# Attention of a transformer layer: q, k and v in 16-bit halves, scores as 64-row matmuls on alternate row halves, v in two parts instead of three

## The chip, the cores and the metric

The kernel runs on one core of a Trainium2 chip. The metric is the device time of one execution in microseconds. The engines are TensorE (PE in the rows; PEld are its weight loads), VectorE (DVE), ScalarE (ACT), GpSimd (POOL) and SyncE (SP), which issues most transfers. Each runs its own queue in order; semaphores join them.

## The reference

Sixteen sequences of 128 tokens, 256 hidden units, 8 query heads of 32 and one key/value head, an MLP of 1024; everything in 32-bit floats.

```python
def ada_rms(x, t, w, tw):
    n = x * rsqrt(mean(square(x), axis=-1, keepdims=True) + EPS)
    return n * (w * (1.0 + t @ tw.T))[:, None, :]

h = ada_rms(x, cond, ln1_w, ln1_tw)
q, k, v = heads(h @ Wq.T), heads(h @ Wk.T), heads(h @ Wv.T)
q, k = apply_rope(q, pos), apply_rope(k, pos)
scores = einsum('bkgsd,bktd->bkgst', q, k) / sqrt(32)
ctx = einsum('bkgst,bktd->bkgsd', softmax(scores), v)
x = x + ctx @ Wo.T
h = ada_rms(x, cond, ln2_w, ln2_tw)
return x + (silu(h @ Wg.T) * (h @ Wu.T)) @ Wd.T
```

## The kernel before

A sequence t fills the 128 partitions with its tokens. Matmuls need more precision than one pass of reduced 32-bit floats (`F32R`) gives, so each operand is split into a high and a low part, and `three_passes` (lines 622 to 624) forms high x high, high x low and low x high. In the rows, L622 to L624 are these passes, whatever they compute: `mlp_ps<-h_hi,wgu_hi` is the MLP's gate and up, `mlp_ps<-wd_hi,m_hi` its down projection, `bank_a<-wqkv_hi,h_hi` the projection to q, k, v, `bank_b<-wo_hi,cT_hi` the output projection. A name ahead of the comma is the moving operand.

Attention of one sequence:
- `square1`, `rstd1_of`, `norm1_high`, `norm1_low`: the norm. The factor `rstd1` (GpSimd: add eps, power -0.5) is multiplied in behind the projection, in `qkv_out` (v) and `rope` (q, k).
- `project_qkv` (PE), `qkv_out` (ACT, L418), `rope` (DVE), `rope_sum` (POOL).
- `qk_high` (ACT) and `qk_low` (POOL; `q_low` on DVE for the first two) write high and low parts of q and k, side by side, 32-bit. `turn_qk` (PE, L661 and L666) transposes them, two for k and four for q, with the identity as moving operand. `k_out` (ACT, L435, two instructions of 64 partitions) and `q_out` (L440) copy them out of PSUM. k goes into the block-diagonal tile `k_bd`, whose other half is zero, so that one matmul handles two heads.
- `scores` (PE, L682): eight matmuls with 128 rows and 256 columns, four for each half i of the heads.
- `row_max` (DVE, L918), `exps` (ACT, L446), `turn_probs` (PE, L690), `p_high` (ACT) and `p_low` (DVE) for the 16-bit parts of the transposed probabilities.
- `split_v` (POOL) makes three bf16 parts of v beside a column of ones. `context` (PE, L699): 16 matmuls of 97 columns. `context_sums` (DVE, L933, L934) adds the three parts and inverts the denominator, `normalise` (L942) multiplies.
- `turn_context`, `project_out`, `residual`, `norm2`, `turn_x2` follow.

The order of each engine's queue is written out by hand. After a start for sequences 0 to 3 (the calls at the end of each block), `schedule` runs `part` in a loop, two sequences g at a time, with the MLP of the pair before. On PE the attention steps stand between MLP pieces, counted out by `PIECES`. In the start, `first_warm` and `keep_warm` (L636, L629) are matmuls whose result nobody reads; `ada_scale` (L831) and `ada_of` (DVE, L1088) compute the conditioning factors, which `norm1_high` and `norm1_low` need.

## Time and profile before

| | us |
|---|---|
| median of 3 runs | 256.85 (255.57 to 257.86) |
| the profiled execution | 257.69 |
| its span | 255.9 |
| TensorE busy | 245.3 |
| VectorE busy | 181.2 |
| ScalarE busy | 168.8 |
| GpSimd busy | 124.3 |

The span runs from the first to the last instruction in the profile; the execution's time has 1.8 us more around it. Busy times are of this one execution. The ends of matmuls are modelled and overlap the next one, so a rate is read from the distance of starts, not from the length of a record.

### The profile page before, as it was taken

Reading aid. Unit: us, or ns where it says so; the run is one execution under the profiler, and the core shown is the slowest. Engines: PE = TensorE matmul, PEld = TensorE weight load, DVE = VectorE, ACT = ScalarE, POOL = GpSimd, SP = SyncE. Lnnn points to the kernel's source line nnn. Section 1 sums busy time; section 2 is a strip of 40 time slices with the busy share of each in tenths; the row PEclk is TensorE's granted clock in tenths of the full one; section 3 lists DMA queues with packets and bytes.
Section 4 is the critical chain, followed back from the end, with each engine's and each line's share of the span. In section 5 each row is a group of like instructions: output and inputs, shape, how many; then the busy total and the mean of one; then the engine's idle time right before and its main releaser. Section 6 shows DMA issues by size and latency. Waiting matters only on the chain.

```text
span 255.9 us, 6608 instructions
## 1 busy us (share of the span) xinstructions
PE 245.3 (96%) x2071; PEld 232.6 (91%) x2071; DVE 181.2 (71%) x429; ACT 168.8 (66%) x483; POOL 124.3 (49%) x223
## 2 busy tenths in 40 slices
PE   6999788999999999999999999999999999999995
PEld 2787567999999999999999999999999999999995
DVE  5589775687778778687759778678759767575352
ACT  3789796885856776677666785687656774652230
POOL 1356977179824655165714564364715661343140
PEclk9999997999999999999999999999999999999999
DMA  6894342000010000000010001000010001000101
GB/s 187 291 406 125 113 140 85 0 3 1 3 42 0 3 1 28 12 0 0 0 41 0 0 0 41 0 0 0 0 41 0 0 0 44 1 3 0 44 0 41
DMA packets 6399, 10.84 MB, mean 42 GB/s; under 512 B 1136, under 2 KB 2032, under 8 KB 6256
## 3 DMA queue, kind: packets, MB, share of 16 engines
q1 hardware_dynamic: 5952, 10.32, 11.6%
q10 hardware_dynamic: 432, 0.34, 0.5%
q8 instruction: 8, 0.13, 0.2%
q14 instruction: 7, 0.06, 0.1%
HBM read 8.55 MB, written 2.10 MB: 42 GB/s over the span
## 4 chain that ended last, share of the span: by engine, by line
PE 86%; DVE 5%; ACT 3%; issue 3%; DMA 1%; ACTq 0%
PE mlp_ps L622 18%; PE mlp_ps L623 17%; PE mlp_ps L624 17%; PE half_ps L682 5%; PE half_ps L690 5%; PE half_ps L699 4%; PE bank_b L666 2%; PE bank_a L622 2%; PE bank_a L623 2%; PE bank_a L624 2%; PE bank_a L661 2%; PE bank_b L622 2%; DMA lnw_sb<-in_ln_w_dram 1%; PE bank_a L711 1%; PE bank_b L623 1%
## 5 line engine op out<-in xcount | busy, mean ns | idle before, releaser
L622 PE MATMUL mlp_ps<-h_hi,wgu_hi 128*128 (+1 forms) x256 | 74.7, 292 | 0.0
L623 PE MATMUL mlp_ps<-h_lo,wgu_hi 128*128 (+1 forms) x256 | 71.9, 281 | 0.0
L624 PE MATMUL mlp_ps<-h_hi,wgu_lo 128*128 (+1 forms) x256 | 71.9, 281 | 0.0
L309 POOL TENSOR_TENSOR m_lo<-wgu_sb,m_hi 128x512 fp32r<-128x512 f32 x31 | 40.0, 1290 | 43.7 <-ACT m_hi L491 43.7
L622 PEld LDWEIGHTS mlp_ps<-h_hi,wgu_hi 128*128 128x128 f32 x256 | 48.6, 190 | 0.1
L623 PEld LDWEIGHTS mlp_ps<-h_lo,wgu_hi 128*128 128x128 f32 x256 | 48.6, 190 | 0.0
L624 PEld LDWEIGHTS mlp_ps<-h_hi,wgu_lo 128*128 128x128 f32 x256 | 48.3, 189 | 0.0
L983 DVE SCALAR_TENSOR_TENSOR wgu_sb<-wgu_sb,mlp_ps 128x512 f32<-128x512 f32 x32 | 22.0, 687 | 32.9 <-ACT wgu_sb L486 32.9
L446 ACT ACTIVATE probs<-half_ps,minus_max 128x128 f32<-128x128 f32 x120 | 34.4, 379 | 13.4 <-DVE minus_max L918 13.4
L622 PE MATMUL mlp_ps<-wd_hi,m_hi 128*128 128x256 f32 x128 | 38.3, 299 | 0.0
L623 PE MATMUL mlp_ps<-wd_lo,m_hi 128*128 128x256 f32 x128 | 36.1, 282 | 0.0
L624 PE MATMUL mlp_ps<-wd_hi,m_lo 128*128 128x256 f32 x128 | 35.9, 281 | 0.0
L491 ACT ACTIVATE m_hi<-wgu_sb 128x512 fp32r<-128x512 f32 x32 | 20.3, 636 | 11.7 <-DVE wgu_sb L990 11.6
L486 ACT ACTIVATE wgu_sb<-mlp_ps 128x512 f32<-128x512 f32 x32 | 19.2, 601 | 11.6 <-PE mlp_ps L624 11.0
L303 POOL TENSOR_TENSOR var<-ms,eps 128x1 f32<-128x1 f32 x16 | 3.0, 190 | 45.4 <-ACT junk L465 45.4
L624 PEld LDWEIGHTS mlp_ps<-wd_hi,m_lo 128*128 128x128 f32 x128 | 24.2, 189 | 0.0
L623 PEld LDWEIGHTS mlp_ps<-wd_lo,m_hi 128*128 128x128 f32 x128 | 24.2, 189 | 0.0
L622 PEld LDWEIGHTS mlp_ps<-wd_hi,m_hi 128*128 128x128 f32 x128 | 24.0, 188 | 0.1
L924 DVE SCALAR_TENSOR_TENSOR pT_lo<-half_ps,pT_hi 128x512 f16<-128x512 f32 x30 | 19.3, 684 | 5.8 <-ACT pT_hi L453 5.8
L990 DVE SCALAR_TENSOR_TENSOR wgu_sb<-wgu_sb,mlp_ps 128x512 f32<-128x512 f32 x32 | 21.9, 685 | 0.9
L453 ACT ACTIVATE pT_hi<-half_ps 128x512 f16<-128x512 f32 x30 | 16.5, 601 | 9.1 <-PE half_ps L690 9.1
L918 DVE TENSOR_REDUCE minus_max<-half_ps 128x4 f32<-128x512 f32 x30 | 19.3, 683 | 0.7 <-PE half_ps L682 0.6
(143 smaller groups left out, 586.0 us busy)
## 6 DMA issues: line engine op xcount, KB each, us to landing
wgu_sb<-in_wgu_dram SPq DMA_DIRECT2D x2, 1024.0 KB, 7.3
xT_sb<-in_xT_dram SPq DMA_DIRECT2D x7, 256.0 KB, 3.0
x_sb<-in_x_dram SPq DMA_DIRECT2D x7, 256.0 KB, 3.1
out_dram<-x_sb SPq DMA_DIRECT2D x7, 256.0 KB, 2.0
wd_sb<-in_wd_dram SPq DMA_DIRECT2D x1, 1024.0 KB, 10.4
tw_sb<-in_tw_dram SPq DMA_DIRECT2D x2, 256.0 KB, 3.7
wqkv_sb<-in_wqkv_dram ACTq DMA_DIRECT2D x1, 320.0 KB, 3.4
x_sb<-in_x_dram SPq DMA_DIRECT2D x2, 128.0 KB, 3.3
```

The source lines that it names most:

```text
L309: nc.gpsimd.tensor_tensor(m_lo[:, 2 * q:2 * q + 2], act_m[q % 2], m_hi[:, 2 * q:2 * q + 2].bitcast(F32), ALU.subtract).then_inc(m_lo_done, 1)
L446: e = nc.scalar.activation(probs[:, h], head_bank(t, i)[:, (h % HH) * S:(h % HH + 1) * S], ACT.Exp, bias=minus_max[:, h:h + 1])
L453: nc.scalar.activation(pT_hi[:, HH * i:HH * i + HH], head_bank(t, i).rearrange("p (h t) -> p h t", t=S), ACT.Copy, scale=P_SCALE).then_inc ...
L486: nc.scalar.activation(th, mlp_ps[:, k:k + 2, 0], ACT.Tanh, scale=0.5).then_inc(tanh_done, 1)
L491: nc.scalar.activation(m_hi[:, 2 * q:2 * q + 2], act_m[q % 2], ACT.Copy).then_inc(m_hi_done, 1)
L622: nc.tensor.matmul(out_ap, a_hi, b_hi, start=first, stop=False)
L623: nc.tensor.matmul(out_ap, a_hi, b_lo, start=False, stop=False)
L624: return nc.tensor.matmul(out_ap, a_lo, b_hi, start=False, stop=last)
L918: nc.vector.tensor_reduce(minus_max[:, half], head_bank(t, i).rearrange("p (h t) -> p h t", t=S), AX.X, ALU.max, negate=True).then_inc(max ...
L924: nc.vector.scalar_tensor_tensor(pT_lo[:, half], head_bank(t, i).rearrange("p (h t) -> p h t", t=S), P_SCALE, pT_hi[:, half], ALU.mult, AL ...
L983: nc.vector.scalar_tensor_tensor(sg, th, 1.0, mlp_ps[:, k:k + 2, 0], ALU.add, ALU.mult).then_inc(gate_done, 1)
L990: nc.vector.scalar_tensor_tensor(act_m[q % 2], sg, 0.5, mlp_ps[:, k:k + 2, 1], ALU.mult, ALU.mult).then_inc(m_done, 1)
```

## The change

All q, k and v values are now scaled by a bound that keeps them inside the range of 16-bit floats, and the scale is taken out again in the softmax and the context.

- **The bound.** `qkv_weight_norms` (ACT) squares and sums the projection weights, `bound_terms` (DVE) multiplies by the squared conditioning factors, `bound_sum` (PE) sums over partitions with a tile of ones, `unscales` (DVE) takes the maximum. `scales` and `v_unscales` (POOL) form its powers -0.5 and +0.5. `rstd1_of` multiplies by the first.
- **q and k** are split into two `F16` parts, and transposed with a 16-bit identity (`ident_half` makes it). A 64-row block holds the high and low part of one head, blocks 0 and 1 are heads r and r + 4. k's tile has five slots, high and low in turn, so that two transposes give (high, low) and (low, high). `k_bd` and its zeros go; `k_out` is one instruction.
- **Scores**: sixteen matmuls of 64 rows and 128 columns, alternately on rows 0 to 63 into one bank and rows 64 to 127 into the other. Both banks' waits stand before the first.
- **Maxima**: `row_max` reduces to `raw_max` and a second instruction multiplies by `unscale`; `exps` scales by it too.
- **v** has two 16-bit parts; the context matmuls have 65 columns, the sums 256 values; `normalise` multiplies by two factors.

```diff
-VW = 3 * HD + 1
+VW = 2 * HD + 1
...
+BOUND_SCALE = 2 * HID * 2.0**-30
+BOUND_MIN = 1e-30
...
-                wait(pool, var1_done, t + 1)
-                nc.gpsimd.tensor_tensor(rstd1[:, s:s + 1], var1[:, s:s + 1], minus_half[:], ALU.pow).then_inc(rstd1_done, 1)
+                wait(pool, var1_done, 2 * t + 1)
+                nc.gpsimd.tensor_tensor(raw_rstd1[:, s:s + 1], var1[:, s:s + 1], minus_half[:], ALU.pow).then_inc(var1_done, 1)
+                wait(pool, var1_done, 2 * t + 2)
+                if isinstance(t, int) and t == 0:
+                    pool.wait_ge(qkv_scale_done, 1)
+                nc.gpsimd.tensor_tensor(rstd1[:, s:s + 1], raw_rstd1[:, s:s + 1], qkv_scale[:], ALU.mult).then_inc(rstd1_done, 1)
...
-                nc.gpsimd.tensor_tensor(v_rest[:], v, parts[:, 0:HD], ALU.subtract).then_inc(v_step, 1)
...
-                nc.gpsimd.tensor_tensor(parts[:, 2 * HD:3 * HD], v_rest[:], parts[:, HD:2 * HD],
-                                        ALU.subtract).then_inc(v_done, 1)
+                wait(pool, v_step, t + 1)
+                nc.gpsimd.tensor_tensor(parts[:, HD:2 * HD], v, parts[:, 0:HD], ALU.subtract).then_inc(v_done, 1)
...
-                nc.gpsimd.tensor_tensor(k_hl[:, 1], roped[:, NQ:NQ + 1].broadcast_to([P, 4, HD]), k_hl[:, 0].bitcast(F32),
+                nc.gpsimd.tensor_tensor(k_hl[:, 1:4:2], roped[:, NQ:NQ + 1].broadcast_to([P, 2, HD]), k_hl[:, 0:3:2],
...
-                for i in range(2):
-                    rows = slice(64 * i, 64 * i + 64)
-                    k = nc.scalar.activation(k_bd[rows, :, i], qkv_bank(t)[rows, 0:2 * S].rearrange("p (l t) -> p l t", l=2), ACT.Copy)
-                k.then_inc(k_ready, 1)
+                nc.scalar.activation(k_st[:], turned16(qkv_bank(t))[:, 0:2], ACT.Copy).then_inc(k_ready, 1)
...
-                                             bias=minus_max[:, h:h + 1])
+                                             bias=minus_max[:, h:h + 1], scale=unscale[:])
...
+            def qkv_weight_norms():
+                act.wait_ge(qkv_w_hi, 1)
+                for c in range(C):
+                    norm = nc.scalar.activation(w_junk[:], wqkv_hi[:, c].bitcast(F32), ACT.Square, accum_out=w_norm[:, c:c + 1])
...
             qkv_weight_high()
+            qkv_weight_norms()
...
-                    mm = nc.tensor.transpose(qkv_bank(t)[:, i * S:(i + 1) * S],
-                                             k_hl[:, i].rearrange("p r d -> p (r d)").bitcast(F32), ident_sb[:])
+                    mm = nc.tensor.transpose(turned16(qkv_bank(t))[:, i],
+                                             k_hl[:, i:i + 4].rearrange("p r d -> p (r d)"), ident16[:])
...
-                for i in range(2):
-                    if not second(t):
-                        wait(pe, ctx_done, i + 1 if isinstance(t, int) and t == 2 else 2 * (t - 1) + i + 1)
-                    for a in range(2):
-                        for l in range(2):
-                            mm = nc.tensor.matmul(head_bank(t, i)[:, a * 2 * S:(a + 1) * 2 * S], q_st[:, 2 * i + a],
-                                                  k_bd[:, l].rearrange("p h t -> p (h t)"), start=(l == 0), stop=(l == 1))
-                    mm.then_inc(scores_mm, 1)
+                if not second(t):
+                    wait(pe, ctx_done, 2 if isinstance(t, int) and t == 2 else 2 * t)
+                for r in range(HH):
+                    for l in range(2):
+                        for i in range(2):
+                            rows = slice(64 * i, 64 * i + 64)
+                            mm = nc.tensor.matmul(head_bank(t, i)[:, r * S:(r + 1) * S], q_st[rows, r], k_st[rows, l],
+                                                  start=(l == 0), stop=(l == 1))
+                            if r == HH - 1 and l == 1:
+                                mm.then_inc(scores_mm, 1)
...
+            def bound_sum():
+                pe.wait_ge(bound_in, 1)
+                for c in range(C):
+                    mm = nc.tensor.matmul(half_ps[1][:, 4 * C * B:4 * C * B + B], ones[:], w_bound[:, c], start=(c == 0), stop=(c == C - 1))
+                mm.then_inc(bound_mm, 1)
...
-                nc.vector.tensor_reduce(minus_max[:, half], head_bank(t, i).rearrange("p (h t) -> p h t", t=S), AX.X, ALU.max,
-                                        negate=True).then_inc(max_done, 1)
+                nc.vector.tensor_reduce(raw_max[:, half], head_bank(t, i).rearrange("p (h t) -> p h t", t=S), AX.X, ALU.max,
+                                        negate=True).then_inc(raw_max_done, 1)
+                wait(dve, raw_max_done, 2 * t + i + 1)
+                nc.vector.tensor_scalar(minus_max[:, half], raw_max[:, half], unscale[:], None, ALU.mult).then_inc(max_done, 1)
...
-                nc.vector.tensor_tensor(ctx_n[:, half], ctx_sum[:, half], rden_of(t, i).unsqueeze(2).broadcast_to([P, HH, HD]),
-                                        ALU.mult).then_inc(ctx_done, 1)
+                nc.vector.scalar_tensor_tensor(ctx_n[:, half], ctx_sum[:, half], v_unscale[:],
+                                               rden_of(t, i).unsqueeze(2).broadcast_to([P, HH, HD]), ALU.mult, ALU.mult).then_inc(ctx_done, 1)
...
             rope_angles()
             ada_of(0)
+            bound_terms()
             qkv_weight_low()
+            unscales()
+            ident_half()
             norm1_low(0, 0)
```

The following rows are TensorE's queue at the start of the program, before (the warm-ups are `mlp_ps<-pT_hi`, the conditioning factors `half_ps<-cond_sb,tw_sb`).

```order
L636 MATMUL mlp_ps<-pT_hi 128x512 x7
L831 MATMUL half_ps<-cond_sb,tw_sb 128x16 x4
L636 MATMUL mlp_ps<-pT_hi 128x512 x6
L622 MATMUL bank_a<-wqkv_hi,h_hi 128x320
L623 MATMUL bank_a<-wqkv_lo,h_hi 128x320
```

And with the change:

```order
L673 MATMUL mlp_ps<-pT_hi 128x512 x7
L870 MATMUL half_ps<-cond_sb,tw_sb 128x16 x4
L879 MATMUL half_ps<-w_bound,ones 128x16 x2
L673 MATMUL mlp_ps<-pT_hi 128x512 x6
L659 MATMUL bank_a<-wqkv_hi,h_hi 128x320
L660 MATMUL bank_a<-wqkv_lo,h_hi 128x320
```

The two matmuls of `bound_sum` now stand ahead of the second group of warm-ups.

DVE's queue in the loop, between the low part of the context (`cT_lo`) and the residual (`x_sb`), before; `wgu_sb` are the MLP's gate and `h_lo` the low part of the norm:

```order
L947 TENSOR_TENSOR cT_lo<-bank_a,cT_hi 128x256
L990 SCALAR_TENSOR_TENSOR wgu_sb<-wgu_sb,mlp_ps 128x512
L882 SCALAR_TENSOR_TENSOR h_lo<-xT_sb,ada,h_hi 128x128 x2
L918 TENSOR_REDUCE minus_max<-half_ps 128x4 x2
L952 TENSOR_TENSOR x_sb<-x_sb,bank_b 128x256
```

And with the change:

```order
L998 TENSOR_TENSOR cT_lo<-bank_a,cT_hi 128x256
L1041 SCALAR_TENSOR_TENSOR wgu_sb<-wgu_sb,mlp_ps 128x512
L929 SCALAR_TENSOR_TENSOR h_lo<-xT_sb,ada,h_hi 128x128 x2
L965 TENSOR_REDUCE raw_max<-half_ps 128x4
L968 TENSOR_SCALAR minus_max<-raw_max,unscale 128x4
L965 TENSOR_REDUCE raw_max<-half_ps 128x4
L968 TENSOR_SCALAR minus_max<-raw_max,unscale 128x4
L1003 TENSOR_TENSOR x_sb<-x_sb,bank_b 128x256
```

Each maximum is followed by its rescale, and the residual comes two instructions later.

## Rows read from the trace of the kernel before

**Rows 1.** The page, part 1: busy us, share of the span, instructions

```profile
PE 245.3 (96%) x2071; PEld 232.6 (91%) x2071; DVE 181.2 (71%) x429; ACT 168.8 (66%) x483; POOL 124.3 (49%) x223
```

**Rows 2.** Busy times by stretch, their sum over 60 to 220 us

```profile
sum 160.00, PE 158.68 PEld 156.15 DVE 120.94 ACT 110.25 POOL 80.21; mean PE 39.67 PEld 39.04 DVE 30.23 ACT 27.56 POOL 20.05
```

**Rows 3.** Who waited for whom, 60 to 220 us: total us, times, longest

```profile
PE half_ps L682 <- issue: 1.0, 6, 0.2
```

**Rows 4.** The chain of waits, 144 to 173 us: start, length, what

```profile
144.49 0.95 PE half_ps L682 x8
...
153.86 0.71 PE half_ps L699 x16
...
154.57 0.19 PE mlp_ps L622
...
155.35 0.22 PE bank_a L661 x2
...
155.57 0.44 PE bank_b L666 x4
...
157.01 0.17 issue
```

**Rows 5.** TensorE matmuls in order of time: start, length, what

```profile
148.29 0.28 PE L622 MATMUL mlp_ps<-wd_hi,m_hi 128*128 128x256 f32 x1
148.41 0.29 PE L623 MATMUL mlp_ps<-wd_lo,m_hi 128*128 128x256 f32 x1
...
153.75 0.21 PE L699 MATMUL half_ps<-v_parts,pT_lo 128*128 128x97 bf16 x1
...
154.36 0.21 PE L699 MATMUL half_ps<-v_parts,pT_lo 128*128 128x97 bf16 x1
```

**Rows 6.** Weight load and matmul behind a wait at 40 us

```profile
39.88 0.10 PEld L699 LDWEIGHTS half_ps<-v_parts,pT_hi 128*128 128x128 f16 x1 [1.40 <-issue]
...
39.91 0.20 PE L699 MATMUL half_ps<-v_parts,pT_hi 128*128 128x97 bf16 x1 [1.19 <-DVE pT_lo L924]
```

**Rows 7.** The start: the chain of waits, then DVE and ACT timelines

```profile
5.54 1.89 PE half_ps L831 x8
...
7.43 2.56 PE mlp_ps L636 x6
...
12.66 0.27 PE mlp_ps L623
...
18.76 0.15 PE bank_a L624
...
7.53 0.38 DVE L1088 TENSOR_SCALAR ada<-half_ps,lnw_sb 128x16 f32<-128x16 f32 x2 [1.35 <-PE half_ps L831]
...
11.63 0.29 ACT L418 ACTIVATE v_sb<-bank_a,rstd 128x32 f32<-128x32 f32 x1 [0.53 <-PE bank_a L624]
```

**Rows 8.** Timelines of ACT, then PE, then DVE, in the loop

```profile
149.21 1.17 ACT L446 ACTIVATE probs<-half_ps,minus_max 128x128 f32<-128x128 f32 x4
...
155.69 0.77 ACT L435 ACTIVATE k_bd<-bank_a 64x256 fp32r<-64x256 f32 x2 [1.29 <-PE bank_a L661]
...
156.48 0.60 ACT L440 ACTIVATE q_st<-bank_b 128x512 fp32r<-128x512 f32 x1
...
151.17 1.04 PE L690 MATMUL half_ps<-ident_sb,probs 128*128 128x128 f32 x8
...
168.71 0.21 PE L699 MATMUL half_ps<-v_parts,pT_hi 128*128 128x97 bf16 x1
...
167.64 1.28 DVE L924 SCALAR_TENSOR_TENSOR pT_lo<-half_ps,pT_hi 128x512 f16<-128x512 f32 x2
```

**Rows 9.** Busy times and granted clock of the stretch 40 to 45 us

```profile
40.00:45.00 5.00, 5.00 (x39) 4.61 (x39) 2.38 (x8) 2.54 (x9) 2.92 (x9) 0.66 0.16 54
```

**Rows 10.** Instruction groups of DVE: busy us, mean ns, idle before

```profile
L934 DVE TENSOR_REDUCE ctx_sum<-half_ps 128x128 f32<-128x384 f32 x30 | 15.8, 526 | 0.0
...
L933 DVE RECIPROCAL half_ps<-half_ps 128x4 f32<-128x4 f32 x30 | 5.6, 187 | 5.7 <-PE half_ps L699 5.6
```

97 lines of the change are left out of this document (67 added, 30 removed).

## The prediction, made before the changed kernel was run

> **What bounds the kernel now.** I read the page's first part, then the busy times by stretch, the list of waits, and the chain of waits. TensorE (PE) is busy 245.3 of the 255.9 us [rows 1]. In the 160 us from 60 to 220 us it is busy 158.7 us, VectorE (DVE) 120.9, ScalarE (ACT) 110.3, GpSimd (POOL) 80.2 [rows 2]: there TensorE sets the pace, and the one wait of it that comes back is ahead of the scores, six times, 1.0 us in all [rows 3]. The chain runs from one TensorE group to the next; what a group takes of the chain is its price, since nothing lies beside it [rows 4]: the scores of one sequence 0.95 us, the 16 context matmuls 0.71 us and then a first MLP matmul of 0.19 us (against 0.12 for the plain step, [rows 5]), the turning of k and q 0.22 + 0.44 = 0.66 us, and 0.17 us of "issue" ahead of one score group in two. Whatever shortens a TensorE group after 40 us comes off the end, as long as no other engine becomes late. The MLP matmuls and the output and qkv projections aren't touched. Before 40 us a chain through all engines decides.
>
> **Rate of the matmuls.** Two matmuls of 256 columns start 0.12 us apart; the context's, of 97 columns, make 14 steps from 153.75 to 154.36 us, 0.0436 each [rows 5]. A column thus costs 0.45 to 0.47 ns, the lower figure from many steps. By it I estimate 128 columns at 0.057 us and 65 columns at 0.029 us.
>
> **Turning k and q (six transposes).** Now 0.66 us for six of 32-bit data, 0.11 each, twice what 128 columns should cost; I read this as the pace of the 4-byte weight loads. With 16-bit tiles they should no longer set it; the nearest row is the context's 16-bit load, of which one is hidden every 0.0436 us [rows 5]. So 6 x 0.057 = 0.34 us. But the first 32-bit load behind a short 16-bit matmul is only partly hidden, as behind the context now (0.19 instead of 0.12 us, [rows 4]); behind 57 ns matmuls I put it at 0.05. New price 0.39, saving 0.27 us. Bounds: 0 (16-bit transposes no faster) to 0.32.
>
> **Scores.** Eight matmuls of 256 columns become sixteen of 128 columns, in pairs that use upper and lower 64 rows of the array and write different banks. No row of this trace has a 64-row matmul. If a pair runs side by side, 8 x 0.057 = 0.46, plus 0.05 for the 32-bit load behind it: saving 0.44 us. If none overlaps, 16 x 0.057 + 0.05 = 0.96 us: nothing saved. I take the first, because the two matmuls share neither rows nor bank and each pair's two loads cost at most 0.03 us each: in the one place where a 16-bit load stands bare, the matmul starts 0.03 us after it (39.88 to 39.91 us, [rows 6]). The trace shows that TensorE starts a matmul while the last is still in the array (a record lasts 0.28 us, starts are 0.12 us apart, [rows 5]).
>
> The Trainium skill (TensorEngine Tiling (Array Packing), Key Properties) has a rule for each side: tiles execute weight loads and matmuls in parallel, and changing the tiling mode drains the engine. No run here shows either yet. By the first the scores save their 0.44 us; by the second each sequence pays twice for an emptied array, which is my first rival.
>
> **Context.** Sixteen matmuls of 97 columns become 65. By the column rate 16 x 0.029 = 0.46 us; but one load and one matmul must then pass every 0.029 us, and the bare load took 0.03 us [rows 6]. I take 0.031: 0.50 us + 0.08 of exposed 32-bit load = 0.58, against 0.71 + 0.07 now, saving 0.19-0.20 us. Bounds: 0 (loads hold the pace at 0.0436) to 0.24.
>
> **The sum after 40 us.** Turning and scores of sequences 3 to 15, 13 times: 13 x 0.27 = 3.5 and 13 x 0.44 = 5.7 us. Context of sequences 2 to 15: 14 x 0.19 = 2.6 us. Together 11.8 us.
>
> **What the other engines do with it.** ScalarE's copy of k: two instructions, together 0.77 us from 155.69, then q's copy of 0.60 us, and the scores start at 157.18 behind it [rows 8]. One instruction of 128x256 has as many elements a lane as one of the two has now, 0.38, and saves the other. TensorE meanwhile comes to the scores 0.27 us sooner, so the wait of 0.17 us of "issue" shrinks to about 0.07: gains 0.1 us in one sequence of two, 0.6 us in all. Behind the scores DVE now does two small rescales of the maxima, 128x4, each on the path of the exponentials. The nearest row is the reciprocal of 128x4 at 0.19 us [rows 10]; I take 0.2 with its wait. Queued behind it on DVE: the second maximum, the residual and the gate of the MLP. In one sequence of two the exponentials end at 150.38 us (149.21 + 1.17), and the transposes that wait for them start at 151.17, 0.8 us later [rows 8]; the shorter scores take 0.44 of that and the rescale 0.2, so 0.15 us is left, just enough; in the other sequence of the pair ScalarE ends 2 us ahead. DVE gains 0.4 us for the rescales and some 0.1 for the normalise, now with two factors, and loses 2 x 0.13 from sums over 256 instead of 384 values (0.526 us now, [rows 10]): net +0.3 us, where it idles 39 of 160 us [rows 2]. The second context half may now arrive before its low part of the probabilities is written (the last write ends at 168.92 us, 0.2 us after the group's start at 168.71 [rows 8], while the first half shrinks from 0.34 to 0.25 us): 0.07 us in one of two, 0.5 us in all, which eats the gain at the scores. GpSimd loses two v steps and gains one multiplication; it idles half the time [rows 2]. Net of this paragraph: 0, between +1.5 (slack used up) and -1.
>
> **The start.** The added bound stands between the first conditioning matmuls and the warm-up matmuls on TensorE's queue. DVE's ada ends at 7.91 us [rows 7]; two terms of the same small size end near 8.3; bound_sum is four records (the eight of ada took 1.89 us, so 0.95); the six warm-ups (2.56 us) then end near 11.8 instead of 9.99 (7.43 + 2.56) [rows 7]. That is +1.85 us for the first projection. Part of it falls where the clock has already risen (320 columns take 0.27 us at 12.66 us and 0.15 at 18.76, [rows 7]), so +1.65 for the projection's end, on which v's copy at 11.63 waits [rows 7]. ScalarE's two squares of weights, with their readout about 1.3 us, lie in the idle time before x arrives. I estimate DVE's low weights, bound and h_lo done by 11.4 us and GpSimd's scale factors by 11.7, both under cover of TensorE's 11.8; without that cover they would cost nearly the same, 1.7. Given back: 0.12 by the smaller low part of k, 0.27 turning, 0.38 k's copy: +0.9 at the first scores, +1.1 with the rescale. From there to 40 us the chain passes twice through sums (-0.13 each) and once more through turning and k's copy (-0.6), and through one or two rescales: **+0.7 us**. Bounds: 0 to +2.
>
> **The clock.** From 40 to 45 us the granted clock is 0.66 [rows 9]: part of this stretch ran at 1.2 GHz, after a stretch in which TensorE waited (a wait of 1.19 us stands before the context at 39.91, [rows 6]). It costs 1.7 us now (3.4 us at half speed). With a longer start this may vanish or come twice: +-1.7 us, centre 0.
>
> **Result.** -11.8 + 0 + 0.7 = -11.1 us: the span 255.9 becomes 244.8. The profiled execution took 257.69 us, 1.8 us around its span, and would take 246.6. The median of the three runs is 0.84 us lower, 256.85, so the forecast for the median is **245.8 us**.
>
> **Rivals.**
> - *A drain at each change between full-height and 64-row matmuls.* For it: a matmul's record outlasts the next start by 0.16 us [rows 5], the part of the array's depth that is hidden now; if the array must be empty before the row split changes, that is laid bare twice a sequence, 26 x 0.16 = 4.2 us. Against it: nothing in this trace. 250.0 us, chance 0.18. This is also what the skill's rule on changing the mode would make of it.
> - *The pairs don't run side by side* (the change doesn't do what it says): the scores save nothing, 5.7 us back, 251.5 us. For it: the loads and matmuls alternate one by one on one queue. Against: disjoint rows and banks. Chance 0.11.
> - *The exponentials become late*: if the rescale costs 0.4 instead of 0.2, or DVE reaches the maxima later because the gate stands ahead of them, the transposes of probabilities wait 0.3 us in one of two sequences, and the q copy holds the scores by another 0.1: 7 x 0.4 = 2.8 us. 248.6 us, chance 0.10.
> - *Slower than before:* no overlap, and each change of the row split costs more than the depth. Without overlap 5.4 us are left of the gain; 26 changes eat that at 0.21 us each, and the kernel is over 1% slower from 0.31 us each (8.0 us). At 0.35 it gives 260.5 us. For it: an entry into another kind of matmul has a price now too, 0.07 us behind the context [rows 4]. Against it: 0.35 is over twice the depth. Chance 0.03; another 0.02 lies within 1%.
>
> **How the numbers follow.** The forecast's case has 0.56. Its own bounds, clock 1.7, context and waits 1, start 1.3, give 243.2 to 248.5. The drain and no-overlap cases reach to 250 and 251.5. A range from 243.2 to 251.2 holds about 0.93 of the forecast's case, most of the drain and late-exponential cases and half of the no-overlap case, 0.52 + 0.15 + 0.09 + 0.05 = 0.81. A measurement of this kernel can tell about 1%, 2.6 us, from no change. Faster by over 1%: all but the last case, 0.95. Within 1%: 0.02. Slower: 0.03.
>
> **What the changed profile would show.** Turning: 0.34 us on the chain instead of 0.66. Scores: pairs of records with nearly the same start, a group of 0.45 us; a drain would show as a first score matmul, and a first MLP matmul behind, that starts 0.16 us or more late. Context: starts 0.029 to 0.031 us apart. A pair of sequences takes 1.8 us less. The first qkv projection starts near 11.8 us. TensorE stays at 98% busy or more between 60 and 220 us; if it falls under 96%, the third rival is right. The prediction fails if score pairs start 0.057 us apart, or if ScalarE or DVE stand on the chain in the loop.

## The result: 0.8% faster, where 4.3% was forecast

The changed kernel takes 255.79 us (median of 20 runs, 253.96 to 257.27). The kernel before, run beside it, takes 257.61 us (20 runs, 255.57 to 258.59). The ratio is 0.9922, 95% interval [0.9898, 0.9945]. The forecast was 245.8 us with a range of 243.2 to 251.2: its sign was right, its size was not, and the time lies outside the range.

The profiled execution of the changed kernel took 253.96 us with a span of 252.2 us, against 255.9 before. First the busy times (us, share of the span, instructions):

```profile
PE 234.6 (93%) x2203; PEld 217.3 (86%) x2203; DVE 186.8 (74%) x468; ACT 171.0 (68%) x471; POOL 116.0 (46%) x208
```

TensorE lost 10.7 us of work against [rows 1], close to the 11.8 us that the forecast took off, but the span lost only 3.7. So most of the saved work turned into waiting. ScalarE was to lose the second copy of k, and yet it is busy 2.2 us longer. The same windows as in [rows 2] (the columns are the stretch, its length, the busy time and count of PE, PEld, DVE, ACT and POOL, the granted clock, the DMA share and GB/s):

```profile
60.00:220.00 160.00, 157.16 (x1562) 150.82 (x1561) 127.03 (x311) 114.43 (x322) 76.27 (x141) 1.00 0.03 10
```

VectorE has 6.1 us and ScalarE 4.2 us more in these 160 us. The list of waits in the same stretch, which held one wait of TensorE that came back before [rows 3], names a new one, for the exponentials (the total is in us, then times and the longest):

```profile
PE half_ps L729 <- ACT probs L472: 2.0, 6, 0.7
```

Two groups of instructions explain it. The rows give ScalarE's exponentials of before, then of after, then VectorE's new rescale (count, busy us, mean ns, idle before):

```profile
L446 ACT ACTIVATE probs<-half_ps,minus_max 128x128 f32<-128x128 f32 x120 | 34.4, 379 | 13.4 <-DVE minus_max L918 13.4
```

```profile
L472 ACT ACTIVATE probs<-half_ps,minus_max,unscale 128x128 f32<-128x128 f32 x120 | 45.2, 466 | 21.9 <-DVE minus_max L968 21.9
...
L968 DVE TENSOR_SCALAR minus_max<-raw_max,unscale 128x4 f32<-128x4 f32 x32 | 13.5, 423 | 1.1
```

Each exponential now reads its scale from a column of SBUF (`scale=unscale[:]`) besides its bias, and takes 87 ns more, 128 times. The rescale takes 423 ns on average, twice the 0.2 us of the forecast.

**Steady rate.** From the turning of the probabilities of sequence 6 to that of sequence 14, two sequences took 28.24 us before and take 27.19 us now: 1.05 us less, where 1.8 was forecast. This is a quarter of the time between these two turnings (eight sequences), the steadiest part of the program, and I call it "the pair" below. **The start.** The turning of the third sequence's probabilities begins at 37.13 us before and 39.63 after, 2.5 us later: the first projection starts 0.9 us later (9.43 and 10.34), and the way from there takes 29.3 us instead of 27.7. The conditioning matmuls in the chain of waits of the changed kernel (start, length, what; 1.89 us before [rows 7]):

```profile
5.57 1.08 PE half_ps L870 x8
```

From the last sequence's turning to the end both take 34.2 us.

**TensorE's groups in the loop.** TensorE in order of time (start, length, what):

```profile
140.10 0.19 PE L738 MATMUL half_ps<-v_parts,pT_lo 128*128 128x65 f16 x1
140.22 0.19 PE L738 MATMUL half_ps<-v_parts,pT_hi 128*128 128x65 f16 x1
...
141.26 0.29 PE L698 MATMUL bank_a<-ident,k_hl 128*128 128x128 f16 x2
141.39 0.39 PE L703 MATMUL bank_b<-ident,q_hl 128*128 128x128 f16 x4
141.58 0.36 PE L659 MATMUL mlp_ps<-h_hi,wgu_hi 128*128 x1
...
143.19 0.28 PE L661 MATMUL mlp_ps<-h_hi,wgu_lo 128*128 x1
143.41 0.62 PE L720 MATMUL half_ps<-k_st,q_st 64*128 64x128 f16 x16
143.96 0.38 PE L659 MATMUL mlp_ps<-h_hi,wgu_hi 128*128 x1
144.18 0.28 PE L660 MATMUL mlp_ps<-h_lo,wgu_hi 128*128 x1
...
149.92 0.60 PE L729 MATMUL half_ps<-ident_sb,probs 128*128 128x128 f32 x4
150.79 0.65 PE L729 MATMUL half_ps<-ident_sb,probs 128*128 128x128 f32 x4 [0.26 <-ACT probs L472]
```

Turning k and q takes 0.32 us to the next start (141.26 to 141.58). The context's matmuls of one half start 0.03 us apart, and its second half starts 0.12 us after the last of the first, in one sequence of two. The sixteen score matmuls need 0.55 us to the next start, so the pairs do overlap (sixteen in a row at 0.057 would need 0.91). But the group starts 0.22 us after the MLP matmul ahead of it, where one start follows another in 0.12, and the second MLP matmul behind it starts another 0.22 us after the first. To compare kernels I take the stretch from the last MLP start ahead of the scores to the second behind them, here 143.19 to 144.18, 0.99 us. Before, the rows were:

```profile
144.21 0.28 PE L624 MATMUL mlp_ps<-h_hi,wgu_lo 128*128 x1
144.32 1.11 PE L682 MATMUL half_ps<-k_bd,q_st 128*128 128x256 f32 x8
...
145.40 0.28 PE L623 MATMUL mlp_ps<-h_lo,wgu_hi 128*128 x1
```

This is 1.19 us: the scores save 0.20 us in this sequence, not 0.44.

In the other sequence of the pair the scores stand behind the turning of the context (`bank_a<-ident_sb,ctx_n`). From its start to the second MLP matmul behind the scores, first before, then after:

```profile
156.60 0.41 PE L711 MATMUL bank_a<-ident_sb,ctx_n 128*128 128x128 f32 x2
...
158.33 0.28 PE L623 MATMUL mlp_ps<-h_lo,wgu_hi 128*128 x1
```

```profile
155.41 0.38 PE L750 MATMUL bank_a<-ident_sb,ctx_n 128*128 128x128 f32 x2
...
156.61 0.28 PE L660 MATMUL mlp_ps<-h_lo,wgu_hi 128*128 x1
```

That is 1.73 and 1.20 us, 0.53 less, of which 0.17 is the wait of "issue" [rows 4]. So the two sequences of a pair save 0.73 us here, where the forecast had 0.88 for the scores.

**Between the scores and the probabilities.** VectorE, ScalarE and GpSimd behind the scores of 143.41, in three fences:

```profile
145.12 0.68 DVE L965 TENSOR_REDUCE raw_max<-half_ps 128x4 f32<-128x512 f32 x1
145.84 0.90 DVE L968 TENSOR_SCALAR minus_max<-raw_max,unscale 128x4 f32<-128x4 f32 x1
...
147.37 0.23 DVE L968 TENSOR_SCALAR minus_max<-raw_max,unscale 128x4 f32<-128x4 f32 x1
```

```profile
146.77 1.50 ACT L472 ACTIVATE probs<-half_ps,minus_max,unscale 128x128 f32<-128x128 f32 x4 [1.43 <-DVE minus_max L968]
...
149.21 1.53 ACT L472 ACTIVATE probs<-half_ps,minus_max,unscale 128x128 f32<-128x128 f32 x4
```

```profile
145.42 1.29 POOL L339 TENSOR_TENSOR m_lo<-wgu_sb,m_hi 128x512 fp32r<-128x512 f32 x1 [1.14 <-ACT m_hi L517]
```

The first rescale takes 0.90 us and ends at 146.74. GpSimd's subtraction ends at 146.71. The second rescale, with GpSimd idle, takes 0.23. In the whole trace 9 of the 32 rescales take over 0.3 us, and each of the nine ends 0.02 to 0.03 us behind a subtraction of GpSimd. The exponentials of the second half end at 150.74, and the transposes of this half wait for them: 150.79 instead of 150.35. Before, the first half's exponentials of the same place were these (the second half's are in [rows 8]):

```profile
147.15 1.14 ACT L446 ACTIVATE probs<-half_ps,minus_max 128x128 f32<-128x128 f32 x4 [0.49 <-DVE minus_max L918]
```

From the first score matmul to these it took 2.83 us before (144.32 to 147.15) and takes 3.36 now (143.41 to 146.77), though VectorE reaches the first maximum 0.4 us sooner: 0.53 us later by the blocked rescale. Behind them ScalarE has no gap up to the end of the second half, and both groups of four are longer, 1.50 and 1.53 us for 1.14 and 1.17: 0.7 us more. So the exponentials end about 1.3 us later behind the scores, 7.33 us for 6.06.

The blocking was visible before the change too, on an instruction with both operands in SBUF, the scaling of x2:

```profile
L958 DVE TENSOR_SCALAR x2n<-x_sb,rstd x16: 343/352/1382, 32.5 to 232.1; 128x256 f32 x10, 128x256 f32<-128x256 f32 x6
...
164.91 1.38 DVE L958 TENSOR_SCALAR x2n<-x_sb,rstd 128x256 f32 x1
```

```profile
164.85 1.30 POOL L309 TENSOR_TENSOR m_lo<-wgu_sb,m_hi 128x512 fp32r<-128x512 f32 x1 [2.15 <-ACT m_hi L491]
```

The first row gives the least, median and greatest duration: 343 ns at least, 1382 ns beside m_lo. The forecast did not ask what kind of instruction the rescale would be.

The Trainium skill (SBUF — State Buffer, "SBUF: two separate sides") describes a port pair that VectorE and GpSimd share as an exclusive lock, held for a whole instruction, for VectorE's instructions with two SBUF inputs or in a two-port mode. By that rule the rescale can't be done before GpSimd's instruction, which started first; the trace agrees, 146.74 against 146.71 us. Which of the two conditions the rescale meets, no run here shows.

**The clock.** The granted clock by stretch, the changed kernel:

```profile
36.00:38.00 2.00, 0.76 (x5) 0.33 (x3) 1.96 (x3) 0.70 (x3) 2.00 (x3) 1.00 0.12 40
38.00:40.00 2.00, 0.83 (x4) 0.86 (x5) 1.98 (x6) 2.00 (x8) 0.49 (x1) 0.66 0.80 249
40.00:42.00 2.00, 1.58 (x8) 0.99 (x6) 1.16 (x4) 1.80 (x6) 1.81 (x2) 0.50 0.04 13
42.00:44.00 2.00, 1.52 (x21) 1.35 (x22) 1.63 (x6) 1.08 (x5) 1.54 (x5) 0.50 0.00 0
```

Half speed (1.2 GHz) holds for about 6.8 us here, against 3.4 us before. TensorE was busy 0.76 us in the 2 us ahead of the fall, the first row. The 3.4 us more cost at most another 1.7 us; in the last two rows TensorE was busy 1.58 and 1.52 of 2 us, so it did not set the pace all the time.

### The profile page after: what moved, and what is told of

It reads as the page before. It is cut to its first block, busy times and chain, and to the rows that moved or that the text cites. A ratio compares the mean times of both kernels' runs of the same rounds, so it can differ in the third digit from the quotient of the medians.

```text
span 252.2 us, 6895 instructions
## 1 busy us (share of the span) xinstructions
PE 234.6 (93%) x2203; PEld 217.3 (86%) x2203; DVE 186.8 (74%) x468; ACT 171.0 (68%) x471; POOL 116.0 (46%) x208
## 4 chain that ended last, share of the span: by engine, by line
PE 59%; ACT 17%; DVE 12%; issue 9%; DMA 2%; ACTq 1%; DVEq 0%
PE mlp_ps L659 13%; PE mlp_ps L661 12%; PE mlp_ps L660 12%; ACT probs L472 7%; PE half_ps L729 5%; DVE raw_max L965 3%; PE half_ps L720 2%; DVE h_lo L929 2%; DVE minus_max L968 2%; PE half_ps L738 2%; PE mlp_ps L774 2%; DMA lnw_sb<-in_ln_w_dram 2%; ACT m_hi L517 2%; ACT wgu_sb L512 1%; ACT q_st L466 1%
## 5 line engine op out<-in xcount | busy, mean ns | idle before, releaser
L659 PE MATMUL mlp_ps<-h_hi,wgu_hi 128*128 (+1 forms) x256 | 76.3, 298 | 0.0
L472 ACT ACTIVATE probs<-half_ps,minus_max,unscale 128x128 f32<-128x128 f32 x120 | 45.2, 466 | 21.9 <-DVE minus_max L968 21.9
L965 DVE TENSOR_REDUCE raw_max<-half_ps 128x4 f32<-128x512 f32 x30 | 20.5, 683 | 0.3 <-PE half_ps L720 0.3
L729 PE MATMUL half_ps<-ident_sb,probs 128*128 128x128 f32 x120 | 18.1, 286 | 2.8 <-ACT probs L472 2.8
```

The costliest lines, as they stand in the source:

```text
L472: e = nc.scalar.activation(probs[:, h], head_bank(t, i)[:, (h % HH) * S:(h % HH + 1) * S], ACT.Exp, bias=minus_max[:, h:h + 1], scale=unsc ...
L659: nc.tensor.matmul(out_ap, a_hi, b_hi, start=first, stop=False)
L729: mm = nc.tensor.transpose(head_bank(t, i)[:, h * S:(h + 1) * S], probs[:, HH * i + h], ident_sb[:])
L965: nc.vector.tensor_reduce(raw_max[:, half], head_bank(t, i).rearrange("p (h t) -> p h t", t=S), AX.X, ALU.max, negate=True).then_inc(raw_m ...
```

## The experiments

Twelve kernels, run at three times, each time beside the kernel before (its medians 257.03, 257.18 and 257.95 us), so medians are compared by their ratio to it.

| run | median us (runs) | ratio [95%] | pair us | score stretch | second turning waits | first projection at | third turning at |
|---|---|---|---|---|---|---|---|
| before | 257.61 (20) | 1 | 28.24 | 1.19 | 0 | 9.43 | 37.13 |
| after | 255.79 (20) | 0.9922 [0.9898, 0.9945] | 27.19 | 0.99 | 0.44 | 10.34 | 39.63 |
| e1 | 248.71 (6) | 0.9659 [0.9617, 0.9700] | 26.72 | 0.99 | 0 | 11.26 | 37.18 |
| e2 | 252.78 (4) | 0.9808 [0.9754, 0.9862] | 26.80 | 0.99 | 0 | 11.29 | 40.37 |
| e3 | 253.81 (4) | 0.9883 [0.9830, 0.9935] | 27.14 | 0.99 | 0.42 | 9.62 | 39.63 |
| e4 | 266.11 (4) | 1.0331 [1.0278, 1.0384] | 28.91 | 1.18 | 0.57 | 8.41 | 41.17 |
| e5 | 252.74 (1) | - | 27.03 | 0.75 | 0.68 | 9.26 | 38.74 |
| e6 | 258.68 (1) | - | 27.43 | 1.23 | 0.21 | 11.30 | 41.19 |
| e7 | 263.75 (4) | 1.0259 [1.0194, 1.0324] | 28.46 | 1.13 | 0.57 | 11.26 | 41.80 |
| e8 | 254.31 (10) | 0.9853 [0.9810, 0.9895] | 27.21 | 0.99 | 0.44 | 9.28 | 38.88 |
| e9 | 254.27 (4) | 0.9854 [0.9818, 0.9890] | 26.85 | 0.99 | 0.16 | 11.30 | 40.39 |
| e10 | 250.11 (1) | - | 26.62 | 0.99 | 0 | 10.18 | 38.24 |
| e11 | 255.81 (4) | 0.9888 [0.9840, 0.9936] | 27.83 | 1.12 | 0 | 11.28 | 38.63 |
| e12 | 247.78 (6) | 0.9598 [0.9563, 0.9634] | 26.71 | 0.99 | 0 | 10.39 | 37.22 |

The score stretch is that of the sequence whose scores stand between MLP matmuls. The wait is that of the second group of transposes, in one sequence of two. Kernels with one run have no interval; only their traces are used. The first projection starts up to 2 us apart in kernels with the same instructions ahead of it, because the eight small conditioning matmuls take 1.07 us in some executions (after, e3, e4, e5, e10) and 1.89 in the others, and the warming matmuls behind them vary too. So the start is compared by the time from the first projection to the third turning, or among executions with the same duration there.

### e1: the factor goes into the copy of q

```diff
-  tensor_reduce(raw_max[:, half], head_bank, max, negate) -> raw_max_done
-  tensor_scalar(minus_max[:, half], raw_max[:, half], unscale[:], ALU.mult) -> max_done
+  tensor_reduce(minus_max[:, half], head_bank, max, negate) -> max_done
-  activation(q_st, turned16(q_bank), Copy)
+  activation(q_st, turned16(q_bank), Copy, scale=unscale[:])
-  activation(probs[:, h], ..., Exp, bias=minus_max[:, h:h+1], scale=unscale[:])
+  activation(probs[:, h], ..., Exp, bias=minus_max[:, h:h+1])
```

> Edit of the changed kernel: the copy of the turned q multiplies by the unscale factor, so the maxima need no second instruction and the exponentials no per-row scale. Theory (exponentials late: their own length 0.47 instead of 0.38 us, and the rescale, up to 0.9 us long where GpSimd runs a long subtraction): exponentials fall back to 0.38 us each, the wait of the second group of transposes of probabilities (0.44 us in one sequence of two) is gone, a pair of sequences takes 26.7 us instead of 27.2, the time is 3.0 us below the changed kernel, about 252.5 to 253. Rival (another wait takes its place at once, or the wait came from TensorE's own order): pair at 27.1 to 27.2, time unchanged.

It takes 248.71 us, 3.4% less than the kernel before and 4 us under the 252.5 to 253 that I expected, since the start gains too. The exponentials are back at their old price (382 ns), and TensorE's wait for them is gone.

The pair falls by 0.47 us, which is the wait of 0.44 and little else; and from the first projection to the third turning it takes 25.9 us instead of 29.3 (the third turning itself comes 2.5 us sooner, behind a first projection 0.9 us later). So the rescale and the scale operand together cost the loop 0.47 us a pair and the start 2.5 to 3.4 us, and are the largest single loss.

### e2: the scale of the exponentials as a constant

```diff
-  bias=minus_max[:, h:h + 1], scale=unscale[:])
+  bias=minus_max[:, h:h + 1], scale=0.0318107)
```

> Edit of the changed kernel: the exponentials' scale is a constant in the instruction instead of one value a row read from a tile; the rescale of the maxima stays. Theory (each operand read per row costs ScalarE about 0.09 us): four exponentials take 1.14 us instead of 1.50, the wait of 0.44 us shrinks under 0.1, pair 26.8 us. Rival (the rescale alone makes them late, the length of the exponentials is a matter of the scaled scores): length stays 0.47 us, pair 27.2.

The mean falls to 378 ns, so the whole 87 ns is the price of reading the scale per row. The pair is 26.80 us with the rescale still there. The Trainium skill (ScalarE: Activation LUTs, "What ACT_TABLE_LOAD costs") gives about 93 ns for each per-row operand of an activation; the rows of the two kernels agree, with 466 - 378 = 88 ns. By the Trainium skill's figure, as an estimate, four exponentials would cost 4 x 0.093 = 0.37 us more; the trace of before had the same thing at the start, two 128x256 activations with and without a bias that is read per row, 494 and 401 ns.

### e3: the rescale with a stride

```diff
-  raw_max = sb("raw_max", [P, NQ])
+  raw_max = sb("raw_max", [P, NQ, 2])      # every second element used
```

> Edit of the changed kernel: the raw maxima lie two elements apart, so that the rescale cannot be run in VectorE's fast form; everything else stays. Theory (the rescale of 0.90 us instead of 0.23 waits for GpSimd's running subtraction because its fast form takes a path the two share): all rescales take 0.2 us, the wait of 0.44 us is gone, pair 26.7 to 26.8 us. Rival (any VectorE instruction with only tile operands in on-chip memory waits there, or the length has another cause): still 0.90 us in one sequence of two, pair 27.2.

The first theory fell. Least, median and greatest duration of the rescale are unchanged:

```profile
L968 DVE TENSOR_SCALAR minus_max<-raw_max,unscale x32: 229/230/1253, 18.3 to 212.5; 128x4 f32<-128x4 f32 x32
```

A stride of two elements on the input doesn't take the rescale out of GpSimd's way, and the pair stays at 27.14 us.

### e4: the kernel before with the two additions alone

```diff
+  tensor_scalar(minus_max[:, half], raw_max[:, half], unit[:], ALU.mult)   # unit = 1
-  bias=minus_max[:, h:h+1])
+  bias=minus_max[:, h:h+1], scale=unit[:])
```

> Edit of the kernel before: only the second instruction on the maxima and the per-row scale of the exponentials are added, both with the factor 1.0; q, k, v and all matmuls stay. Theory (these two make the exponentials late, whatever the matmuls do): exponentials 0.47 us, the 0.8 us that the transposes of probabilities had in one sequence of two are used up, pair 28.5 to 29.1 us instead of 28.24, time 2 to 6 us above before. Rival (the cover of 0.8 us holds, the shorter scores used it up): pair 28.2 us, time within 1 us of before.

In the kernel before, the two additions cost 3.3%, 0.67 us a pair and 4.0 us by the third turning, although its first projection starts 1.0 us sooner. Up to 1.7 us of the 4.0 can be the clock: in this run it was at half speed for 3.4 us around 20 us (18 to 22 us: 0.56 and 0.58), before it was not. The loop's part is what the changed kernel pays before it earns anything.

### e5: eight full-height score matmuls of 128 columns

```diff
-  for i in range(2): matmul(head_bank(t, i)[:, r], q_st[rows, r], k_st[rows, l], start=(l==0), stop=(l==1))
+  matmul(head_bank(t, l)[:, r], q_st[:, r], k_st[:, l], start=True, stop=True)
```

Half of the scores' products are left out and the heads are mixed, so this gives a time only.

> Edit of the changed kernel that leaves half of the scores out: eight matmuls of all 128 rows and 128 columns instead of sixteen of 64 rows; no row split is left in the program. Measured is the stretch from the last MLP matmul ahead of the scores to the second one behind them: 1.19 us before, 0.99 with the change. Theory A (entering and leaving the row split costs about 0.1 us each): the same column time without it, 0.75 us. Theory B (the 0.2 us come from going between 32-bit and 16-bit operands): 0.99 us.

```profile
142.51 0.28 PE L661 MATMUL mlp_ps<-h_hi,wgu_lo 128*128 x1
142.63 0.62 PE L718 MATMUL half_ps<-k_st,q_st 128*128 128x128 f16 x8
...
143.26 0.28 PE L660 MATMUL mlp_ps<-h_lo,wgu_hi 128*128 x1
```

The stretch is 0.75 us, against 0.99. The group starts 0.12 us behind the MLP matmul, not 0.22. Sixteen 64-row matmuls in pairs have the same columns to stream as these eight, so 0.24 us is the price of going into the row split and out of it: 0.10 ahead of the group, 0.12 from its first score matmul to the next MLP matmul (0.55 for 0.43 us) and 0.02 behind. This is the first rival, at 0.12 a change instead of 0.16. (e5 also drops the adding-up of two products in one place of PSUM; that this costs nothing is assumed.) In the other sequence of the pair the step into the split hides in the wait for the copy of q, and the price is 0.16: from the turning of the context to the second MLP matmul 1.04 us against 1.20. The pair gains only 0.16 us from it, because the wait for the exponentials grows from 0.44 to 0.68: what TensorE saves ahead of a late engine comes back as a wait.

### e6: 64-row matmuls without alternation

```diff
-  for r: for l: for i in (0, 1):   # upper, lower, upper, lower ...
+  for i in (0, 1): for r: for l:   # eight upper, then eight lower
```

> Edit of the changed kernel: the eight matmuls of rows 0 to 63 come first, then the eight of rows 64 to 127. Theory (pairs on alternate halves run side by side): the stretch of the scores grows from 0.99 to about 1.4 us (16 x 0.057 instead of 8 x 0.057), pair of sequences plus 0.9 us. Rival (the pace is set by loads or issue, not by overlap): 1.0 us.

The stretch is 1.23 us, 0.24 more than in alternation. Without any overlap eight more steps would cost 8 x 0.057 = 0.46 us, and 1.4 us were expected, so even in this order the two halves overlap in part. Alternation is what makes the scores cheaper than before at all (1.19).

### e7: 16-bit scores at full height, k with zeros

```diff
-  16 x matmul(head_bank(t, i)[:, r], q_st[rows, r], k_st[rows, l])          # 128 columns
+   8 x matmul(head_bank(t, r//2)[:, two heads], q_st[:, r], k_bd[:, l])     # 256 columns
-  activation(k_st, turned16(qkv_bank)[:, 0:2], Copy)
+  for i in (0, 1): activation(k_bd[rows, :, i], turned16(qkv_bank)[rows, 0:2], Copy)
```

> Edit of the changed kernel: 16-bit q and k, but the scores as before, eight matmuls of 128 rows and 256 columns with a block-diagonal k, whose copy takes two instructions again. Theory (the row split saves 0.2 us a sequence, not the 0.44 that was forecast): stretch of the scores 1.2 us, pair plus 0.4 us or a little more where the second copy of k holds the scores, time 2.5 to 4 us above the changed kernel. Rival (the row split was worth nothing because TensorE waits anyway): time as the changed kernel.

The stretch is 1.13 us, so the row split gives 0.14 us in this sequence. But the pair is 1.27 us longer, over four times what that explains, and the median is 8 us above that of the changed kernel, where 2.5 to 4 were expected. TensorE waits for the copy of q:

```profile
PE half_ps L724 <- ACT q_st L472: 1.6, 5, 0.3
```

e11 takes this apart.

### e8: without the bound

```diff
-  qkv_weight_norms(); bound_sum(); bound_terms(); unscales()
+  memset(unscale, 0.0318107)
```

> Edit of the changed kernel: the bound is not computed, its factor is a constant written at the start; norms, products, the sum on TensorE and the maximum are left out. Theory (the bound stands in front of the first projection, about 0.9 us, and the start of the loop is 1.6 us late, of it 1.7 by a longer stretch at 1.2 GHz): the first projection starts at 9.4 us as before, the loop's first turning of probabilities comes 0.5 to 1.5 us earlier, and the time falls by as much. Rival (the start is set by DVE and ScalarE chains that the bound does not touch): the loop starts at the same time, no change.

The first projection starts at 9.28 us. The six kernels with the bound in which the conditioning matmuls took the same 1.89 us (e1, e2, e6, e7, e9, e11) start it at 11.26 to 11.30: the bound delays it by 2.0 us. The profiled run of the changed kernel got about 0.8 us of that back by its faster conditioning matmuls. The third turning comes 0.75 us sooner, within the 0.5 to 1.5 that were expected. Over the whole kernel the median's ratio is 0.9853 without the bound against 0.9922 with it, with intervals whose ends meet (0.9895 and 0.9898). The loop doesn't change (27.21).

### e9: the rescale on ScalarE

```diff
-  vector.tensor_scalar(minus_max[:, half], raw_max[:, half], unscale[:], ALU.mult)
+  scalar.activation(minus_max[:, half], raw_max[:, half], Copy, scale=unscale[:])   # ahead of the four Exp
```

> The changed kernel, with the rescale of the row maxima moved from VectorE to ScalarE: a copy of 128x4 with the factor as scale, just ahead of the four exponentials, which keep their scale operand. In the changed kernel's trace the rescale took 0.23 us on VectorE, and 0.90 us in the groups in which GpSimd's subtraction of m_lo ran beside it. Theory (VectorE's instructions with both operands in SBUF are blocked while GpSimd's subtraction runs, ScalarE's are not): the copy takes about the same 0.2 to 0.3 us each time, never 0.9; the wait of the second group of turned probabilities falls from 0.44 us per two sequences to under 0.1; two sequences take 26.8 to 26.9 us against 27.19; median about 253. Rival (the exponentials' own 87 ns more are the whole delay, and the rescale was hidden): the wait stays at 0.4 us or grows by the copy on ScalarE, two sequences 27.2 to 27.5 us, median 256 or more.

```profile
L472 ACT ACTIVATE minus_max<-raw_max,unscale x32: 283/297/332, 19.8 to 215.7; 128x4 f32<-128x4 f32 x32
```

The copy never takes over 0.33 us, and the pair is 26.85, as the theory of the shared access had it (the median, 254.27, is 1 us above its 253). The wait is 0.16 us, not under 0.1: the copy's 0.3 us now stands in front of the same ScalarE that is late. Moved from VectorE to ScalarE, the rescale loses its worst case and 0.34 us a pair.

### e10: exponentials with both operands, no rescale

```diff
-  tensor_scalar(minus_max[:, half], raw_max[:, half], unscale[:], ALU.mult)
-  Exp, bias=minus_max[:, h:h+1], scale=unscale[:]
+  Exp, bias=zeros[:, h:h+1], scale=eps[:]
```

> The changed kernel without the rescale; the exponentials keep a bias and a scale that are read per row, but both are constants written at the start (0 and 1e-6), so the softmax is left out and the probabilities are all near equal. They still start only after the row maxima. Theory (the rescale and the exponentials' scale operand add up, and either one alone leaves the turned probabilities in time): wait of the second group 0, two sequences 26.8 us as with the constant scale (26.80). Rival (the exponentials' scale operand alone does it): wait 0.3 to 0.44 us, two sequences 27.1 to 27.2 us.

This leaves the softmax out, so it gives a time only. The exponentials take 468 ns, and no wait is left: the pair is 26.62 us. Either addition alone fits into the slack of the loop (e2 and e10), both together don't.

### e11: e1 with scores at full height

> The version with the factor folded into the copy of q, with 128-row scores in place of the 64-row ones: eight matmuls of 256 columns against a k whose rows are zero outside each half, copied by two instructions as in the kernel before. Theory (the score stretch, 0.99 us against 1.13 in the same swap made in the changed kernel, is what the 64-row halves give): two sequences 26.72 + 2 x 0.14 = 27.0 us, median about 251. Rival (the second copy of k, and with it a later q, is the larger part, since the swap in the changed kernel cost 1.27 us per two sequences): two sequences 27.7 to 28.0 us, median 257 or more, with a wait of scores for the copy of q.

The edit is that of e7, made in e1. The rival held: the pair is 27.83 us, 1.11 more than e1. First e11's, then e1's rows of the same place:

```profile
155.42 0.28 PE L667 MATMUL mlp_ps<-wd_hi,m_lo 128*128 128x256 f32 x1
155.75 0.41 PE L754 MATMUL bank_a<-ident_sb,ctx_n 128*128 128x128 f32 x2
156.56 1.04 PE L724 MATMUL half_ps<-k_bd,q_st 128*128 128x256 f16 x8 [0.40 <-ACT q_st L472]
157.36 0.37 PE L665 MATMUL mlp_ps<-h_hi,wgu_hi 128*128 x1
```

```profile
150.39 0.28 PE L661 MATMUL mlp_ps<-wd_hi,m_lo 128*128 128x256 f32 x1
150.51 0.38 PE L750 MATMUL bank_a<-ident_sb,ctx_n 128*128 128x128 f32 x2
151.01 0.62 PE L720 MATMUL half_ps<-k_st,q_st 64*128 64x128 f16 x16
151.56 0.39 PE L659 MATMUL mlp_ps<-h_hi,wgu_hi 128*128 x1
```

From the last MLP start to the turning of the context: 0.33 against 0.12 us, since it must not overwrite k's bank before both copies of k are done. From there to the scores 0.81 against 0.50, since q's copy stands behind k's on ScalarE. From the scores to the next MLP matmul 0.80 against 0.55. So 0.52 of the 0.77 us at this place is the second copy of k. In the other sequence the turning of the context comes 0.20 us later in the same way. ScalarE's row of e11 shows the two copies, 0.77 us together (one instruction takes 0.38 to 0.39 us in the changed kernel):

```profile
154.84 0.77 ACT L467 ACTIVATE k_bd<-bank_a 64x256 f16<-64x256 f16 x2 [1.03 <-PE bank_a L704]
```

The 64-row form gives 0.23 us in this sequence, where its later entry hides in the wait for q, and 0.14 in the other, so about 0.4 us a pair; the other 0.7 of the 1.11 us is what needing only one copy of k gives. The forecast gave the shorter copy of k 0.1 us a pair in the loop.

### e12: e1 with a shorter start

```diff
-  PE:   ada_scale(0); bound_sum(); first_warm(6); project_qkv(0, 0)
+  PE:   ada_scale(0); first_warm(6); bound_sum(); project_qkv(0, 0)
-  DVE:  ...; unscales(); ident_half(); norm1_low(0, 0); norm1_low(1, 1)
+  DVE:  ...; norm1_low(0, 0); unscales(); ident_half(); norm1_low(1, 1)
-  POOL: scales() ahead of the first rstd
+  POOL: scales() behind the first power of rstd
```

> The version with the factor folded into the copy of q, and with the bound's small matmuls behind the second group of warming matmuls in place of ahead of it, VectorE's first low parts ahead of the factor, and GpSimd's first power ahead of the factor's. Theory (TensorE sets the end of the start, and it waited 0.95 us for the bound's terms with the warming matmuls still ahead): the first projection starts about 0.9 us earlier, the turning of the third sequence's probabilities at 36.3 us against 37.18, median 247.9. Rival (the start is set by ScalarE and VectorE after the projections, the factor arrives later than the first v): 37.1 to 37.5 us there and a median of 248.7 or more.

The first projection starts at 10.39 us against 11.26 in e1, and TensorE stays 1.0 us ahead until 29 us (the turning of the second context starts at 29.25 against 30.26). The third turning is nevertheless no earlier (37.22). The likely reason is the clock; e12's stretches:

```profile
30.00:32.00 2.00, 1.38 (x6) 1.35 (x6) 0.42 (x1) 1.42 (x6) 1.42 (x3) 0.65 0.80 235
32.00:34.00 2.00, 1.72 (x11) 1.35 (x10) 1.21 (x4) 1.34 (x4) 0.52 (x2) 0.50 0.26 60
```

e1 has 1.00 in both. So the profiled run of e12 has 3.4 us more at 1.2 GHz just where the gain is lost, up to 1.7 us by the estimate above. The median is 247.78 us, ratio 0.9598 [0.9563, 0.9634] against 0.9659 [0.9617, 0.9700] for e1: the intervals overlap, so e12 may be better by half a per cent, and this isn't settled. Both are faster than the kernel before and than the changed kernel.

## Why the prediction was wrong, point by point

- **Turning k and q**: right. 0.32 us to the next start against a forecast of 0.34 (and 0.08 exposed behind it against 0.05).
- **Context**: right. Starts 0.03 us apart; the second half waits 0.1 us for its low part in one sequence of two, as the forecast said (0.07).
- **Scores**: the mechanism (pairs side by side) was right, 0.55 us. The term of 0.44 was mis-sized: 0.20 measured in one sequence of the pair (1.19 to 0.99) and 0.36 in the other (0.53 less the wait of 0.17). Missing are 0.24 and 0.08 us. The price of the row split is 0.24 and 0.16 (e5); in the second case the old form had cost 0.08 more behind its wait (1.03 us to the next start for 0.95), which makes up for part of it. The forecast had it as a rival with 0.16 a change and chance 0.18, and gave it 0 in its own sum. It came true beside another failure, so no single case of the forecast held the result.
- **The step that failed most: "What the other engines do with it", net 0.** It took the rescale at 0.2 us from the reciprocal [rows 10], an instruction with a PSUM operand; the right neighbour was the SBUF-only scaling of x2, with its 0.34 to 1.38 us. And it listed no cost at all for the scale that the exponentials read per row, though the diff shows it; 4 x 0.087 = 0.35 us on each half's path. Also the slack of 0.8 us [rows 8] was misread: the exponentials that end at 150.38 are the second half's, and the transposes of that half start 0.44 us behind 151.17, so the slack was 1.2 us. It had to carry 0.34 us (TensorE comes sooner behind the scores, 6.95 us for 7.29), 0.53 by the blocked rescale, and the longer exponentials twice, 0.7, since both halves' stand one behind the other on ScalarE: 1.6 us, 0.4 too much. The rescale unblocked (e9), or without the longer exponentials (e2), fits or nearly fits. The list of waits, e1, e2, e9 and e10 show that these make the wait. The third rival named late exponentials and 0.4 us in 7 places, close to the 0.44 measured, but by another way (a rescale of 0.4 us, or maxima that come late) and without the start. Its sign, TensorE under 96% busy between 60 and 220 us, did not show although the wait came: 157.16 of 160 us are 98%. Its other sign did: behind the scores of 143.41 the chain of waits runs through VectorE's first maximum (from 145.21) and rescale (0.91 us) and through ScalarE up to 150.74.
- **The pair**: forecast 1.8 us less. Take off 0.15 at the scores (0.73 for 0.88), 0.44 for the wait of the transposes and 0.1 for the wait inside the context: 1.1, and 1.05 was measured.
- **The start**: the bound delays the first projection by 2.0 us (e8), where the forecast had 1.85; the executions profiled differ by less, 0.9 us, since the conditioning matmuls ahead of it took 1.08 us and not 1.89 [rows 7]. In spite of this the third turning came 2.5 us late, where +0.7 was forecast. The exponentials and the rescale were left out here too: ahead of the loop they stand on the chain themselves, 2.5 to 3.4 us of it by e1, of which the forecast had the two rescales at 0.2 us. The chain of waits of the changed kernel shows it:

```profile
21.05 1.40 ACT probs L472 x4
...
23.68 1.66 ACT probs L472 x5
```

  VectorE's rescale of sequence 2 stands there too, blocked by GpSimd's low weights:

```profile
36.00 1.29 DVE L968 TENSOR_SCALAR minus_max<-raw_max,unscale 128x4 f32<-128x4 f32 x1
```

```profile
35.99 2.50 POOL L349 TENSOR_TENSOR wgu_lo<-wgu_sb,wgu_hi 128x512 fp32r<-128x512 f32 x2
```

  With both gone (e1) this stretch is 1.8 us shorter than before the change (25.9 against 27.7 us).
- **The clock**: +-1.7 was the forecast, centre 0; in the profiled run the half speed came twice as long, at most +1.7.
- **The sum** by spans: forecast 244.8, measured 252.2, 7.4 us apart. The third turning accounts for 1.8 (+2.5 for +0.7). From the third to the last turning, 13 sequences, the time falls by 6.2 us (184.55 to 178.31) where 11.8 were forecast: 5.6 missing. At 0.75 us a pair (1.05 for 1.8), six and a half pairs make 4.9; the remaining 0.7 us is left for all that differs around 40 us, the longer half speed among it. Another 2.7 us of the error of the median come from the way from the profiled run to the median: the forecast subtracted 0.84 us, but this profiled execution (253.96) was the fastest of 20, and the median lies 1.83 above it. Of the 20 runs, 8 lie between 253.96 and 254.34 and 12 between 255.63 and 257.27; no trace of the upper group was taken, and its cause stays open. The clock over the whole run doesn't show the upper group slower: 0.980 in all eight of the lower, 0.987 in eight of the upper twelve. e3 has the same two groups (three runs near 253.8 at 0.98, one of 255.14 at 0.987).
- **What stays open**: how the 3.4 us at the start divide. From the first projection to the third turning, removing the scale operand alone gives 0.2 us (e2, 29.1), removing the rescale alone 1.2 (e10, 28.1), both 3.4 (e1, 25.9). They don't add up, stretches at 1.2 GHz fall into it in some executions, and one profile of each doesn't separate them.

## What to carry to other kernels

Price what a change adds to the engines that are not the bottleneck by the nearest instruction of the same kind: same operands in SBUF or PSUM, same number of per-row operands, and the longest duration in the trace, not the mean. A factor that many small instructions apply can often be put into one copy that exists anyway: here that turned 0.8% into 3.4%. And when work is taken off the bottleneck ahead of a dependent engine, read the slack at the instruction that needs the result, and check it with all its claimants added up, each as often as it stands on the path; one of them alone fitted here, two did not.
